# Attention blocks regrouped into fills, and a replanned instruction order, in a fused attention and FFN kernel

## The diff under test

The work on attention is cut into fills instead of units. A fill is what stands in one buffer S and one slot of P: a full block of 512 queries, or the diagonal block of 512, or those of 384 and 128 side by side, or that of 256. A pair has 4c + 3 fills where it had 4c + 4 blocks (c the span in its sequence), in all 576 instead of 640 blocks, and so 576 Exp instead of 640. Scores are planned in bursts of two fills, which may cross from one pair to the next (288 bursts instead of 320 units). PV of a burst is planned on its own, just ahead of the next burst's scores, instead of behind the scores two units on. The denominators of a pair come in one piece behind its last PV, with a semaphore of their own. A mask is one instruction for a diagonal block (256 instead of 128 for two blocks each), and a sum of two fills is cut in two where their slots aren't neighbours. Pieces of dense work may be cut in halves around attention in all spans instead of every fourth. Durations, latencies and the table of stages in the plan are new. Products, columns and types stay as they were.

```diff
--- before.py
+++ after.py
-LAG = 2
...
-UNITS = [(g, t, j) for g in range(G) for t in range(NPAIR) for j in range(0, 4 * (g % NSP) + 4, 2)]
-LASTUNIT = {(g, t): i for i, (g, t, j) in enumerate(UNITS)}
+BURST = 2
+DIAG = [[(0, 0)], [(1, 0), (3, 384)], [(2, 0)]]
+FILLS = [(g, t, f) for g in range(G) for t in range(NPAIR) for f in range(4 * (g % NSP) + len(DIAG))]
+LASTFILL = {(g, t): k for k, (g, t, f) in enumerate(FILLS)}
...
+def is_full(k):
+    g, t, f = FILLS[k]
+    return f < 4 * (g % NSP)
+
+
+def segments(k):
+
+    g, t, f = FILLS[k]
+    j0 = 4 * (g % NSP)
+    if f < j0:
+        return [(f, -1, 0, SPW, 0)]
+    return [(j0 + d, d, 128 * d, SPW - 128 * d, o) for d, o in DIAG[f - j0]]
+
+
+WIDTH = [sum(n for _, _, _, n, _ in segments(k)) for k in range(len(FILLS))]
...
+def sum_parts(k):
+
+    f = FILLS[k][2]
+    starts = [k - 3, k - 1] if f == 3 else [k - 1]
+    return 1 if all(i % NP != NP - 1 for i in starts) else 2
+
+
+def masked_at(k):
+    return [o for _, d, _, _, o in segments(k) if d >= 0]
+
+
+def slot_free(k):
+
+    old = k - NP
+    if old < 0:
+        return []
+    if is_full(old):
+        return [("attended", old), ("sum", sum_of(old))]
+    return [("den",) + FILLS[old][:2]]
+
+
+
+
+
+LATENCY = {"ACT": 0.235, "DVE": 0.20, "POOL": 0.14, "SP": 0.1}
+PATIENCE = 0.3
+PLEAD = 0.15
+SPLITS = (0, 1, 2, 3)
+SWITCH = {("W", "S"): 0.115, ("D", "S"): 0.115, ("S", "W"): 0.12, ("S", "D"): 0.108, ("D", "W"): 0.113, ("W", "D"): 0.105}
...
+    def copy_out(g, t):
+        n = NPAIR * g + t
+        if n == NPAIR * G - 1:
+            return
+        old = ("scale",) + divmod(n - NU, NPAIR) if n >= NU else None
+        add(("u", g, t), copy, [("attended", LASTFILL[g, t]), old], prio=1)
+
+    sstream, pstream = [], []
     for q in range(SEQS):
-        span = [i for i, (g, t, j) in enumerate(UNITS) if g // NSP == q]
-        for m, i in enumerate(span):
-            g = UNITS[i][0]
-            mine = [k for k in span if UNITS[k][0] == g]
-            att.append((g + 0.95 * (i - mine[0]) / len(mine), [("S", i)] + ([("P", i - LAG)] if m >= LAG else [])))
-        g += 1
-        att += [(g, [("P", i)]) for i in span[-LAG:]]
+        mine = [k for k, (g, t, f) in enumerate(FILLS) if g // NSP == q]
+        at_ = {}
+        for k in mine:
+            g, t, f = FILLS[k]
+            per = 4 * (g % NSP) + len(DIAG)
+            at_[k] = g + 0.95 * (t * per + f) / (NPAIR * per)
+        bursts = [mine[i:i + BURST] for i in range(0, len(mine), BURST)]
+        for b, ks in enumerate(bursts):
+            sstream.append((at_[ks[0]], ks))
+            due = at_[bursts[b + 1][0]] if b + 1 < len(bursts) else FILLS[ks[-1]][0] + 1.0
+            before = at_[ks[0]]
+            groups = [[]]
+            for k in ks:
+                if FILLS[k][2] == 0 and groups[-1]:
+                    groups.append([])
+                groups[-1].append(k)
+            for i, group in enumerate(groups):
+                pos = due - PLEAD * (due - before) * (len(groups) - i)
+                steps = []
+                for k in group:
+                    steps.append(("P", k))
+                    if LASTFILL[FILLS[k][:2]] == k:
+                        steps.append(("N", FILLS[k][:2]))
+                pstream.append((pos, steps, len(sstream) - 1))
...
+        splits = at["s"] >= len(sstream) or FILLS[sstream[at["s"]][1][0]][0] % NSP in SPLITS
+        if d and den[at["d"]][2] not in OPENS and not splits:
+            return s.free["PE"] + d[0], "d", d
+        if dpos >= G and (at["s"] < len(sstream) or at["p"] < len(pstream)):
             d = None
-        if d and den[at["d"]][0] < 0:
-            a = None
-        if a is None and d is None:
+        sc = s_cost() if at["s"] < len(sstream) and (at["p"] >= len(pstream) or pstream[at["p"]][2] > at["s"] - 2) else None
+        pc = p_cost() if at["p"] < len(pstream) else None
+        spos = sstream[at["s"]][0] if at["s"] < len(sstream) else 1e9
+        ppos = pstream[at["p"]][0] if at["p"] < len(pstream) else 1e9
+        cands = []
+        for c, pos, name in ((pc, ppos, "p"), (sc, spos, "s"), (d, dpos, "d")):
+            if c:
+                cands.append((pos, name, c))
+        if not cands:
             return None
-        if a is None:
-            turn_ = "d"
-        elif d is None:
-            turn_ = "a"
-        else:
-            turn_ = "a" if att[at["a"]][0] <= den[at["d"]][0] else "d"
-            if a[0] > d[0] + 0.3:
-                turn_ = "d"
-            elif d[0] > a[0] + 0.3:
-                turn_ = "a"
-        c = a if turn_ == "a" else d
-        return s.free["PE"] + c[0], turn_, c
-
-    def SPLIT(att, at):
-        return at["a"] < len(att) and UNITS[att[at["a"]][1][0][1]][0] % NSP == NSP - 1
+        cands.sort(key=lambda c: c[0])
+        least = min(c[2][0] for c in cands)
+        for pos, name, c in cands:
+            if c[0] <= least + PATIENCE:
+                return s.free["PE"] + c[0], name, c
...
-            def scores(i):
-                g, t, _ = UNITS[i]
+            def scores(k):
+                g, t, _ = FILLS[k]
                 pe.wait_ge(*at["ev", ("Q", g, t)])
-                for k, j, d, q0, n in blocks(i):
-                    for b in (ND + 2 * (k % 2), ND + 1 + 2 * (k % 2)):
-                        if reader.get(b):
-                            pe.wait_ge(*at[reader[b]])
-                        reader[b] = ("exp", k)
-                    if d >= 0:
-                        pe.wait_ge(*at["ev", ("K", g, t)])
+                first = ND + 2 * (k % BURST)
+                for b in (first, first + 1):
+                    if reader.get(b):
+                        pe.wait_ge(*at[reader[b]])
+                    reader[b] = ("exp", k)
+                if not is_full(k):
+                    pe.wait_ge(*at["ev", ("K", g, t)])
+                for j, d, q0, n, o in segments(k):
                     for hh in range(2):
                         r = slice(64 * hh, 64 * hh + 64)
                         mi = nc.tensor.matmul(
-                            out=S[k % 2][:, 512 * hh:512 * hh + n],
+                            out=S[k % BURST][:, 512 * hh + o:512 * hh + o + n],
                             lhsT=Kt[r, T * t + 128 * j:T * t + 128 * j + 128],
                             rhs=QO[g % 2][r, SPW * t + q0:SPW * t + SPW], start=True, stop=True)
-                    mi.then_inc(sem["scores"], 1)
-
-            def denominators(i, b):
-
-                g, t, _ = UNITS[i]
+                mi.then_inc(sem["scores"], 1)
+
+            def denominators(pair_, b):
+
+                g, t = pair_
+                last = LASTFILL[pair_]
                 out = bank[b]
                 pe.wait_ge(*at["ready",])
-                first = i == FIRSTDIAG[g, t]
-                terms = [(P[:, 1024 * (k % NP):1024 * (k % NP) + 1024], d, q0) for k, _, d, q0, _ in blocks(i)]
-                if first:
-                    if reader.get(b):
-                        pe.wait_ge(*at[reader[b]])
-                    reader[b] = ("recip", g, t) if (g, t) != (LAST, NPAIR - 1) else ("olast", 3)
-                    if g % NSP:
-                        pe.wait_ge(*at["sum", i - 1])
-                        terms = [(psum[:, 1024 * h:1024 * h + 1024], -1, 0) for h in range(2)] + terms
-                for e, (p, d, q0) in enumerate(terms):
-                    begin = first and e == 0
+                if reader.get(b):
+                    pe.wait_ge(*at[reader[b]])
+                reader[b] = ("recip", g, t) if (g, t) != (LAST, NPAIR - 1) else ("olast", 3)
+                terms = []
+                if g % NSP:
+                    pe.wait_ge(*at["sum", sum_of(last - len(DIAG))])
+                    terms = [(psum[:, 1024 * h:1024 * h + 1024], -1, 0, 0) for h in range(2)]
+                for k in range(last - len(DIAG) + 1, last + 1):
+                    pe.wait_ge(*at["mask", k])
+                    p0 = 1024 * (k % NP)
+                    terms += [(P[:, p0:p0 + 1024], d, q0, o) for _, d, q0, _, o in segments(k)]
+                for e, (p, d, q0, o) in enumerate(terms):
                     if (g, t) == (LAST, NPAIR - 1):
                         for r in range(0, 128, 32):
-                            o = 512 * (r // 64)
-                            mi = nc.tensor.matmul(out=out[r:r + 32, q0:SPW], lhsT=ones[:], rhs=p[:, o:o + SPW - q0],
-                                                  start=begin, stop=d == 3)
+                            c = 512 * (r // 64) + o
+                            mi = nc.tensor.matmul(out=out[r:r + 32, q0:SPW], lhsT=ones[:], rhs=p[:, c:c + SPW - q0],
+                                                  start=e == 0, stop=e == len(terms) - 1)
                         continue
                     for s in range(2):
                         for hh in range(2):
@@ -1016,29 +1100,27 @@
                                 lo = 256 * m + DEN_CHUNK * s
                                 if lo < q0:
```

(218 more changed lines are left out.)

221 lines of the change are left out of this document (92 added, 129 removed), and 36 rows, old and new, of the table STEP_TABLE.

## The program it belongs to

```python
q, k, v = (proj_heads(x, w, 16) for w in (wq, wk, wv))
mask = triu(full((s, s), -1e8), k=1)
attn = softmax(einsum('bhqd,bhkd->bhqk', q, k) / 8 + mask)
x = layernorm(x + (attn @ v) @ wo.T)
x_prev = concatenate([zeros, x[:, :-1, :]], axis=1)
xr = mu_r * x + (1 - mu_r) * x_prev
xk = mu_k * x + (1 - mu_k) * x_prev
out = sigmoid(xr @ W_r.T) * (square(relu(xk @ W_k.T)) @ W_v.T)
x = layernorm(x + out)
```

## Baseline

| | |
|---|---|
| time, median of 3 runs | 1235.18 us (1233.79 to 1238.94) |
| the profiled execution: span of its slowest core | 1237.4 us (1222.3 to 1237.4 over the cores) |
| TensorE matmul busy | 1174.2 us (95%) |
| VectorE, ScalarE, GpSimd busy | 763.4, 715.3, 388.7 us (62%, 58%, 31%) |
| chain that ended last, by engine | PE 85%, DMA 5%, issue 5%, POOL 2%, DVE 1%, ACT 1% |
| TensorE busy in 0 to 40 us, and in 1150 to 1237 us | 26.03 of 40 us, 75.96 of 87 us |

### One profiled run, no edit

One profiled execution on the slowest core, in us unless ns is written; L12 is line 12 of the kernel. 1 busy time (PEld: TensorE's weight loads), 2 busy tenths in 40 slices (PEclk: granted clock), 3 DMA queues, 4 the chain that ended last, 5 costly groups with the idle time before them and its releaser, 6 DMA issues.

```text
span 1237.4 us, 46537 instructions; the slowest of 8 cores (1222.3 to 1237.4 us)
## 1 busy us (share of the span) xinstructions
PE 1174.2 (95%) x19034; PEld 582.9 (47%) x19044; DVE 763.4 (62%) x1083; ACT 715.3 (58%) x979; POOL 388.7 (31%) x480
## 2 busy tenths in 40 slices
PE   5998999899999999999999999999998999989996
PEld 2455544444444444446655555544444444434453
DVE  0012367567785767852558475655778477776887
ACT  1344657567677777854334544557667677667221
POOL 5001215521164111541216511452116401265152
PEclk9999999999999999999999999999999999989999
DMA  9978558965423258043585626452451426722303
GB/s 135 149 235 233 118 154 194 186 190 172 173 90 110 87 165 234 18 153 113 159 268 185 180 94 230 168 148 91 173 202 53 147 87 197 266 79 87 136 3 136
DMA packets 42688, 185.56 MB, mean 150 GB/s; under 512 B 6392, under 2 KB 7024, under 8 KB 27376
## 3 DMA queue, kind: packets, MB, share of 16 engines
q0 software_dynamic: 19584, 117.45, 33.3%
q1 hardware_dynamic: 22896, 65.13, 16.3%
HBM read 173.91 MB, written 31.72 MB: 166 GB/s over the span
## 4 chain that ended last, share of the span: by engine, by line
PE 85%; DMA 5%; issue 5%; POOL 2%; DVE 1%; ACT 1%; SPq 0%; POOLq 0%; DVEq 0%; ACTq 0%
PE DB L914 54%; PE S L985 11%; PE PVb L1037 11%; PE S L914 6%; PE DB L1020 2%; PE DB L969 2%; DMA ring<-wscr 2%; DMA ring<-wq 1%; ACT P L1117 1%; DMA x<-x 1%; DMA rb<-rscr 0%; POOL krelu L1356 0%; DMA rscr<-rec 0%; POOL rbuf L1349 0%; DMA y<-x 0%
## 5 line engine op out<-in xcount | busy, mean ns | idle before, releaser
L1117 ACT ACTIVATE P<-S 128x1024 bf16<-128x1024 f32 (+3 forms) x640 | 538.4, 898 | 142.4 <-PE S L985 140.9
L914 PE MATMUL DB<-xT,ring 128*32 128x512 bf16 (+1 forms) x3304 | 208.8, 380 | 18.9 <-DMA ring<-wq 13.9
L985 PE MATMUL S<-QO,Kt 64*128 64x512 bf16 (+3 forms) x1280 | 178.8, 352 | 11.3 <-ACT P L1117 8.5
L1037 PE MATMUL PVb<-P,Vt 128*32 128x512 bf16 (+3 forms) x2560 | 178.0, 355 | 2.8 <-DVE P L1162 2.4
L1371 POOL TENSOR_TENSOR QO<-u_s,rb 128x512 bf16<-128x512 f32 x63 | 88.9, 1412 | 279.8 <-DMA rb<-rscr 278.6
L1307 POOL DMA_DIRECT2D ring<-wscr x88 | 51.2, 582 | 335.9 <-PE DB L914 251.9
L914 PEld LDWEIGHTS DB<-xT,ring 128*32 128x32 bf16 (+1 forms) x3304 | 109.1, 97 | 90.4 <-issue 26.0
L1189 DVE TENSOR_TENSOR psum<-psum,P 128x2048 bf16<-128x2048 bf16 x96 | 121.1, 1262 | 37.4 <-ACT P L1117 36.3
L1162 DVE TENSOR_TENSOR P<-P,tri_s 128x512 bf16<-128x512 bf16 x128 | 71.6, 560 | 94.5 <-ACT P L1117 94.3
L914 PE MATMUL DB<-xk,ring 128*32 128x512 bf16 (+1 forms) x1824 | 112.3, 382 | 5.3 <-issue 2.8
L914 PE MATMUL DB<-ring,QO 128*32 128x512 bf16 (+1 forms) x1807 | 111.4, 379 | 4.6 <-issue 2.9
(11 more groups left out here) (145 smaller groups left out, 1401.0 us busy)
## 6 DMA issues: line engine op xcount, KB each, us to landing
ring<-wscr POOLq DMA_DIRECT2D x88, 1024.0 KB, 6.6
rb<-rscr SPq DMA_DIRECT2D x126, 128.0 KB, 4.0
x<-x SPq DMA_DIRECT2D x28, 512.0 KB, 6.2
y<-x SPq DMA_DIRECT2D x28, 512.0 KB, 5.6
wscr<-ring SPq DMA_DIRECT2D x12, 1024.0 KB, 8.2
xT<-xt POOLq DMA_DIRECT2D x6, 1024.0 KB, 11.4
ring<-wq POOLq DMA_DIRECT2D x8, 256.0 KB, 22.5
ring<-wk POOLq DMA_DIRECT2D x8, 256.0 KB, 23.0
```

The source lines that it names most:

```text
L914: mi = nc.tensor.matmul(out=out[r:r + w], lhsT=lhs[:, r:r + w], rhs=rhs, start=(cch == 0), stop=(cch == NCH - 1))
L985: mi = nc.tensor.matmul(out=S[k % 2][:, 512 * hh:512 * hh + n], lhsT=Kt[r, T * t + 128 * j:T * t + 128 * j + 128], rhs=QO[g % 2][r, SPW * ...
L1037: mi = nc.tensor.matmul(out=PVb[r:r + 32, q0:SPW], lhsT=Vt[:, D * j + 128 * t + r:D * j + 128 * t + r + 32], rhs=P[:, o:o + n], start=j == ...
L1117: nc.scalar.activation(out=P[:, p0:p0 + 1024].rearrange("p (h w) -> p h w", w=512)[:, :, 0:n], in_=S[k % 2][:].rearrange("p (h w) -> p h w ...
```

## Expected

The prediction took TensorE to bound the kernel where the change acts; 1235.2 us less 5.4 for fewer entries into scores' row tiles and 2 for durations and finer cutting gave 1227.8, so 1228 us, range 1211 to 1243 us.

## Measured

New time over old: 1.0427, so slower.

The changed kernel takes 1288.43 us (median of 4 runs) against 1237.06 us for the kernel before beside it: a ratio of 1.0427, interval 1.0395 to 1.046. It is slower by 51 us.

What follows compares the result with a forecast made beforehand.

Steps and rivals of the forecast that it cites:

- fewer changes of tile shape: On TensorE, scores' row tiles are entered 288 times instead of 320: 32 x 0.17 = 5.4 us less, all on the path.
- better durations: In the plan, better durations and finer cutting of dense work return a few us at most; 2 us put on it.
- a rival of 15 us: Two Exp outlast one dense run; 0.2 us paid at 75 of 288 bursts, about 1243 us; chance of any slowdown over 0.5% 0.20.
- TensorE is the limit: TensorE, busy 95% of the span with 85% of the chain, keeps its columns; only what lies between its runs can go.
- TensorE waits only 8.5 us for Exp and 2.4 us for masks: TensorE's waits ahead of scores and for masks are small, so durations and finer cutting can return a few us at most.

## Looking back

### Why the prediction was wrong

The kernel became 4.3% slower (1288.4 us against 1237.1, interval 3.95% to 4.6%) where 0.6% faster was forecast, and the time lies above the range of 1211 to 1243 us. The step that failed is the sum itself: 1235.2 us, less 5.4 for fewer changes of tile shape, less 2 for better durations, with nothing for the shorter distance from Exp to PV and nothing for the new table of stages. The first was left to a rival of 15 us with a small chance, the second was not mentioned; measured one at a time in the changed kernel they cost 22 to 33 us and 13 to 24 us.

**The main cause is the place of PV, close behind its own Exp.** With the old table of stages in the changed kernel, moving PV from in front of the next scores to two bursts behind its own (a burst is two fills), and nothing else, took the time from 1275.4 to 1242.7 us (from 3.25% to 0.43% over the kernel before); the gaps inside PV (over 60 ns from one pass to the next, beyond its columns) fell from 144 to 9 a core, and from 31.1 to 5.8 us. With the new table kept, the same move returned 22 us (1288.4 to 1266.5). **The second cause is the new table**, which lists the pieces of dense work in their order. It costs 13 us in the changed kernel (1288.4 with it, 1275.4 with the old one), 24 us with PV two bursts behind (1266.5 and 1242.7), and 45 us put alone into the kernel before (1280.7 us against 1235.6). So what each is worth depends on the other; both undone together return 46 of the 51 us.

TensorE's clock carries a part of both costs. Over the eight cores of the profiled executions the mean granted clock was 0.982 with PV in front and the old table, and 0.990 with PV moved two bursts behind; in the kernel before it was 0.984 with the new table alone, and 0.991 without. As an estimate from these shares and the spans, that is at most 10 of the 33 us and 9 of the 45 us. The clock fell behind waits of TensorE (at 270 us of the changed kernel behind one of 3.73 us), but no run held it fixed, so its part is not shown apart from theirs.

Point by point:

- *TensorE is the limit, its columns stay, only what lies between its runs can go.* True, but read in one direction. What lies between its runs, or inside one, can also grow, and an engine at 62% or 58% of the span can be the one that TensorE waits for at one place in every burst.
- *Fewer entries into the scores' row tiles give back 5.4 us; the side on which PV stands doesn't matter, as it doesn't change their number.* The number did fall, from 320 to 288. But the price of an entry depends on what stands in front: at the median 108 ns from dense work, 119 ns from PV, 161 ns from denominators, and 96 ns to leave. Of 288 entries 171 now come from PV and 42 from denominators. As an estimate with those medians, entering and leaving cost 320 x 0.204 = 65.3 us before and about 63 us after: some 2.5 us saved, half of the forecast, and not where the matter was decided.
- *TensorE waits only 8.5 us for Exp and 2.4 us for masks, so at most a few us are to be had.* This is the reading behind the failed sum. As a bound on what better durations return it may stand, but those small waits were left over by an order in which PV stands two units behind; they say nothing of what a shorter distance costs. The sum carried them over to an order in which the distance was gone, where TensorE waited 18.6 us for masks, and where the gaps ahead of PV and inside it grew by 44 us.
- *The strongest way to the other side: two Exp of 2.05 us don't fit into a dense run of 1.84 us, and 0.2 us is paid at 75 of 288 bursts: 15 us, 1243 us in all.* The mechanism is the right one, and its size per place too: the changed kernel shows 147 gaps inside PV of 0.25 us in the mean, 36.5 us. What was too small was the number of places (147, not 75), which was assumed and not read from a row, and the chance of 0.20 for any slower outcome. Missing were PV that follows its scores directly (11.7 us in gaps, after 3.3) and the masks, which share VectorE's queue with longer work: TensorE waited for them up to 2.9 us at a time.
- *The new durations are worth 2 us.* Put alone into the kernel before they cost 0.9%; the old ones put back into the changed kernel change nothing that can be measured (1.0393 against 1.0427, overlapping intervals). Only with the old table and PV two bursts behind are the new ones the better, by 0.7% (1242.7 against 1250.1 us).
- *The new table was not weighed at all.* It reorders dense work only, and alone it made the kernel before 3.6% slower. Part of what it does shows as waits of scores for Exp (22.9 us in 47 places instead of 8.5 in 17); most of its 45 us was not traced to single waits.

What stays open: which rows of the new table cost most, and by which waits, was not tried. With old table and PV two bursts behind, the merged diagonal blocks, the denominators in one piece, the halves everywhere and the new durations together end 0.43% over the kernel before (0.26% to 0.61%); which of them, and what each is worth alone, wasn't taken apart.

### What to carry to other kernels

A small wait in a profile is the wait that the present order leaves over; before shortening the distance between a producer and its consumer, put the producer's whole latency (here two Exp of 1.94 us, a change of engine on either side, and a mask) against the work that will stand between, and count at how many places it falls short. A busy share doesn't show such waits where ends are modelled: look for weights that are loaded in two parts, or for a group with the same count and mean but more busy time. The same table cost 13, 24 or 45 us here, depending on the order rule beside it, so change one of the two at a time and time each alone.

### What the runs showed of the hardware

About half of the late masks have a cause of their own. Of TensorE's 24 waits for masks on the slowest core of the changed kernel (18.6 us), 12 (10.0 us) ended with a mask of usual length that began only as VectorE finished an earlier operation; the other 12 (8.6 us) ended with a mask that itself took over 600 ns. The median mask of one block takes 286 ns, and 20 of the 256 took over 600 ns. Each of these 20 overlapped an element-wise operation of GpSimd and ended 0.15 to 0.16 us behind the end of one; of the 236 shorter masks 23 overlapped one too and took 0.56 us at most. In the kernel before it is 20 of 128, all of them too. No run moved GpSimd's work away, so this is read from the traces alone. The longest, in the timeline of the changed kernel:

```profile
101.28 2.87 DVE L1244 TENSOR_TENSOR P<-P,tri_s 128x256 bf16<-128x256 bf16 x1
101.50 2.49 POOL L1459 TENSOR_TENSOR QO<-u_s,rb 128x512 bf16<-128x512 f32 x2
...
104.41 0.40 PE L1121 MATMUL PVb<-P,Vt 128*32 128x512 bf16 x4 [2.89 <-DVE P L1244]
```

The mask takes ten times its median and ends 0.16 us after the second of GpSimd's two operations, and TensorE stands idle for 2.89 us. The Trainium skill, page "SBUF — State Buffer", section "SBUF: two separate sides", says that a VectorE operation with two inputs in SBUF, as the mask has, shares a pair of ports with a GpSimd operation that reads SBUF: whichever starts first gets the pair for its whole instruction, and the other is blocked fully. The trace agrees in that the mask ends just behind GpSimd's work; but it is recorded as started 0.22 us ahead of it, and it sat out two operations, not one.

A long wait of TensorE can cost more than itself. On the slowest core of the changed kernel its granted clock was 1.00 in 262 to 270 us, and 0.50 (1.2 in place of 2.4 GHz) in 270.2 to 273 us, behind a wait of 3.73 us; a dense run of 32 matmuls took 3.56 us there, and 1.91 us four microseconds later:

```profile
269.19 0.34 PE L1104 MATMUL DB<-P,choose 128*32 128x128 bf16 x5 [3.73 <-issue]
...
270.00 3.56 PE L995 MATMUL DB<-ring,xr 128*32 128x512 bf16 x32
...
274.46 1.91 PE L995 MATMUL DB<-ring,kact 128*32 128x512 bf16 x32
```
